# The down-products of a mixture's last two experts, taken in plain f32 instead of from a rounded copy and its remainder

## The diff under test

Of each step's eight experts, the last two (`e` = 6 and 7) have no `high` and no `low` any more: `down` waits for `act` itself, reads `act` as plain f32 with the same weights read as f32, and has four matmuls in place of eight. The other six are as before. The counts of `m_hi` and `m_lo` grow by six a step, and `act` of experts 0 and 1 waits for the down-product that read its buffer in the step before.

```diff
+PAIRED = E0 - 2
...
         def down(s, e):
             n = s * E0 + e
-            pe.wait_ge(sig("m_lo"), n + 1)
+            if e < PAIRED:
+                pe.wait_ge(sig("m_lo"), s * PAIRED + e + 1)
+                parts = [(half, k) for half in (act_hi, act_lo) for k in range(KC)]
+                weight = w2[:, e, :, :]
+            else:
+                pe.wait_ge(sig("m_act"), n + 1)
+                parts = [(act, k) for k in range(KC)]
+                weight = w2[:, e, :, :].bitcast(F32)
             bank = banks.take(pe, "m2", n)
-            parts = [(half, k) for half in (act_hi, act_lo) for k in range(KC)]
             for t in range(PT):
                 for i, (half, k) in enumerate(parts):
-                    last = pe.matmul(bank[:, t * D:(t + 1) * D], half[:, e % 2, k, t * P:(t + 1) * P], w2[:, e, k, :],
+                    last = pe.matmul(bank[:, t * D:(t + 1) * D], half[:, e % 2, k, t * P:(t + 1) * P], weight[:, k, :],
                                      start=i == 0, stop=i == len(parts) - 1)
...
# scalar: high(q, 6) and high(q, 7) of every step are taken out
-                high(q, 6)
-                high(q, 7)
...
-            if back:
-                high(q, 6)
-                high(q, 7)
...
         def low(s, e):
             n = s * E0 + e
-            g.wait_ge(sig("m_hi"), n + 1)
+            g.wait_ge(sig("m_hi"), s * PAIRED + e + 1)
...
                 low(q, 5)
-                low(q, 6)
-                low(q, 7)
...
             v.wait_ge(sig("ul_out"), n + 1)
-            if n >= 2:
-                v.wait_ge(sig("m_lo"), n - 1)
+            if e >= 2:
+                v.wait_ge(sig("m_lo"), s * PAIRED + e - 1)
+            elif s:
+                v.wait_ge(sig("m2_ps"), n - 1)
             v.scalar_tensor_tensor(act[:, e % 2, :, :], gs[:, n % ER, :, :], ...
```

## The program it belongs to

```python
g = jnp.minimum(p1[..., 0::2], LIMIT)
lin = jnp.clip(p1[..., 1::2], -LIMIT, LIMIT)
act = g * jax.nn.sigmoid(ALPHA * g) * (lin + 1.0)
p2 = jnp.einsum('bsei,ehi->bseh', act, mlp2_weight.astype(jnp.float32)) + ...
combined = jnp.einsum('bseh,bse->bsh', p2, combine)
out = (xc + combined.astype(jnp.bfloat16)).astype(x.dtype)
```

## The kernel as it stood

| what | value |
|---|---|
| time, median of 3 runs | 2125.4 us (2123.68 to 2129.94) |
| the profiled execution's own time | 2127.73 us |
| its span in the trace | 2125.9 us |
| PE (TensorE) busy | 1959.0 us, 92% of the span |
| DVE (VectorE) busy | 1382.6 us, 65% |
| ACT (ScalarE) busy | 1030.1 us, 48% |
| POOL (GpSimd) busy | 972.0 us, 46% |
| `act_hi`, ACT, 64 copies | 40.1 us, 628 ns each |
| `act_lo`, POOL, 64 subtractions | 90.4 us, 1417 ns each |

### One profiled run, no edit

The page is one execution under the profiler, slowest core; times in us unless marked ns, Lnnn a source line. Parts: engine busy times, 40 slices in busy tenths (PEclk is TensorE's granted clock), DMA queues, the critical chain, the costliest instruction groups (busy, mean ns, idle before and its releaser), DMA issues.

```text
span 2125.9 us, 53677 instructions
## 1 busy us (share of the span) xinstructions
PE 1959.0 (92%) x22085; PEld 1631.0 (77%) x22085; DVE 1382.6 (65%) x3093; ACT 1030.1 (48%) x2080; POOL 972.0 (46%) x762
## 2 busy tenths in 40 slices
PE   7999999999999999857787689999999999989994
PEld 5677777777777777546676579999999999988883
DVE  6667676767676766558777675555566455456983
ACT  3666666666666665514444444333245234334551
POOL 1555555555555555524444342443433343344441
PEclk9999999999999999979999889999999999999996
DMA  7001020101010101041230120000121000030000
GB/s 256 30 18 48 19 75 18 49 21 51 16 56 11 48 11 41 13 149 40 70 110 11 50 85 8 18 12 13 48 76 52 24 25 18 17 126 26 11 16 16
DMA packets 58787, 95.80 MB, mean 45 GB/s; under 512 B 6520, under 2 KB 51328, under 8 KB 56192
## 3 DMA queue, kind: packets, MB, share of 16 engines
q1 hardware_dynamic: 55696, 84.33, 12.1%
q10 hardware_dynamic: 2848, 8.04, 1.0%
HBM read 69.93 MB, written 22.41 MB: 43 GB/s over the span
## 4 chain that ended last, share of the span: by engine, by line
PE 41%; DVE 6%; issue 4%; POOL 3%; ACT 2%; DMA 1%; SPq 0%; POOLq 0%; DVEq 0%; ACTq 0%
PE psum L262 13%; PE psum L273 9%; PE psum L1936 4%; PE psum L1924 2%; PE psum L1299 2%; PE psum L1312 2%; PE psum L1910 2%; PE psum L2428 2%; PE psum L243 2%; POOL b_act_lo L1443 1%; DVE b_act L1509 1%; PE psum L222 1%; PE psum L2462 1%; ACT e_pr L2567 1%; DMA b_wvals_in<-wvals 1%
## 5 line engine op out<-in xcount | busy, mean ns | idle before, releaser
L811 POOL TENSOR_TENSOR a_sm<-a_sm,a_rsum 128x1024 f32<-128x1024 f32 x256 | 480.2, 1895 | 384.3 <-DVE a_rsum L845 381.9
L833 DVE CUSTOM_DVE_ANT_0 a_sm<-psum,a_strip 128x1024 f32<-128x1024 f32 x256 | 312.1, 1220 | 145.7 <-PE psum L667 145.6
L748 ACT ACTIVATE a_sm<-a_sm,a_mn 128x1024 f32<-128x1024 f32 x256 | 293.9, 1148 | 27.4 <-DVE a_mn L833 26.2
L753 ACT ACTIVATE a_pT<-psum 128x512 f32<-128x512 f32 x256 | 151.6, 592 | 274.7 <-PE psum L680 274.7
L680 PE MATMUL psum<-ident,a_sm 128*128 128x128 f32 x2048 | 275.8, 277 | 5.7 <-POOL a_sm L811 4.5
L680 PEld LDWEIGHTS psum<-ident,a_sm 128*128 128x128 f32 x2048 | 224.4, 141 | 63.2 <-issue 46.3
L695 PE MATMUL psum<-a_pT,a_V 128*64 128x256 f32 x2048 | 249.0, 385 | 0.6 <-ACT a_o L759 0.6
L695 PEld LDWEIGHTS psum<-a_pT,a_V 128*64 128x64 f32 x2048 | 136.1, 136 | 77.3 <-issue 22.1
L840 DVE COPY a_pT<-psum 128x512 f32<-128x512 f32 x256 | 175.0, 684 | 13.3 <-PE psum L680 6.0
L2020 ACT ACTIVATE g_val<-psum 128x512 f32<-128x512 f32 x64 | 38.2, 598 | 216.7 <-PE psum L1936 216.7
L1443 POOL TENSOR_TENSOR b_act_lo<-b_act,b_act_hi 128x512 fp32r<-128x512 f32 x64 | 90.4, 1417 | 107.9 <-ACT b_act_hi L1350 107.9
(11 more groups left out here) (344 smaller groups left out, 4183.9 us busy)
## 6 DMA issues: line engine op xcount, KB each, us to landing
a_strip<-table SPq DMA_DIRECT2D x16, 960.0 KB, 6.6
oT<-a_o SPq DMA_DIRECT2D x64, 128.0 KB, 1.8
b_oT_in<-oT SPq DMA_DIRECT2D x8, 1024.0 KB, 5.4
a_raw<-in_a_wqkv SPq DMA_DIRECT2D x7, 384.0 KB, 3.3
s_x<-in_x_rev SPq DMA_DIRECT2D x4, 512.0 KB, 7.3
b_x_in<-in_x SPq DMA_DIRECT2D x8, 256.0 KB, 5.7
b_w<-in_m_w ACTq DMA_DIRECT2D x1, 2048.0 KB, 10.3
x<-b_x SPq DMA_DIRECT2D x8, 256.0 KB, 2.2
```

The costliest lines, as they stand in the source:

```text
L748: a.activation(sm[:, st % RING, :], sm[:, st % RING, :], ACT.Exp, scale=-1.0, bias=mn[:, at:at + 1], accum_out=rsum[:, at:at + 1]).then_in ...
L753: a.activation(probs(st, 0), psum[:, 4, :].rearrange("p (k q) -> p k q", k=4), ACT.Copy).then_inc(sig("pT_act"), 1)
L811: g.tensor_tensor(sm[:, st % RING, :], sm[:, st % RING, :], rsum[:, at:at + 1].broadcast_to([P, T]), ALU.mult).then_inc(sig("scaled"), 1)
L833: v.tensor_tensor_reduce(out=sm[:, st % RING, :], in0=scores_banks(hl).rearrange("p c n -> p (c n)"), in1=strip[:, pair % 2, hl, qt * P:qt ...
```

## Measured

New time over old: 0.9961, so close to no change.

| | before | changed |
|---|---|---|
| time, median of 5 runs | 2125.89 us (2123.68 to 2129.94) | 2118.42 us (2114.21 to 2121.17) |
| ratio, 95% interval | 1 | 0.9961 (0.9944 to 0.9978) |
| profiled execution: span, mean granted clock | 2125.9 us, 0.967 | 2117.1 us, 0.968 |

A forecast was written before the change was run, and what follows sets the result against it. TensorE was taken to set the mixture's pace, with 51.3 us of waits for GpSimd's subtraction. Steps 2 to 7 gain 6 us, step 8 gains 1.2, step 9 loses 1.3: sum 6, plus 1 for the clock, 2118.5 us, range 2112.5 to 2124.

The forecast's parts named there:

- this saved time: ScalarE's and GpSimd's time saved on copies and subtractions of experts 6 and 7: claimed off the path, adding nothing.
- The end of a step: Steps 2 to 7, `by` to next up-products: 4.25 us instead of 5.24, a gain of 1.0 us a step.
- The single microsecond allowed for the clock: Mixture: shorter TensorE gaps may spare a little of the half-clock stretches, for which 1 us was added.
- The six ends of steps 2 to 7: Mixture, steps 2 to 7: 1.0 us gained at each step's end, 6 us in six steps.
- Step 8: End of step 8: a 2.55 us wait goes, two products grow by 1.3 us, a gain of 1.2 us.
- step 9: End of step 9: down 7 waits for nothing, so the step loses 1.3 us.
- The price of the f32 product: Down-products of experts 6 and 7: about 1.70 us as plain f32 against 1.05 paired, 0.65 us more TensorE each.
- The slower outcome named in the prediction: Mixture: f32 products at half clock, saved waits returning at next step's start, about 2134 us; slower by over 0.3%: chance 0.08.

## Review

### Why the prediction was right, and which of its terms was too small

**The main cause is the wait that went.** In the mixture TensorE sets the pace and, at each step's end, waited for a rounded copy on ScalarE and a subtraction on GpSimd, one after the other. With the wait taken out ahead of two experts' down-products and these kept in their paired form, on older values (the two experts' copies and subtractions are out there too), the kernel took 2099.48 us against 2128.43, ratio 0.9873. The change removes the same wait but pays for it with a dearer product, and so gets 2118.42 us against 2125.89, ratio 0.9961.

**It is not the work taken off ScalarE and GpSimd.** With all copies and subtractions put back, but TensorE not waiting for them, the time was 2118.57 us against 2128.43, ratio 0.9958, as good as without them. The prediction said that this saved time is off the path, and that held.

**The end of a step came out as forecast.** The forecast had 4.25 us in place of 5.24, from the start of `by`, the plain f32 product ahead of the last two down-products, to the next up-products: two f32 down-products without a gap. The trace has 4.22 us, with the pair at 3.43. By the Trainium skill ("FP8 and Floating Point Precision", TensorE Precision Notes) true f32 takes four passes through the array. The rows agree roughly: 0.424 us for a plain f32 matmul of 128x256 (two records of 0.212) against 0.117 for an fp32r one (0.93 us for eight), 3.6 times.

**The whole, 7.5 us against a forecast of 7, hides terms that were too small, and its closeness is in part luck.** In the profiled executions the mixture gained 11.25 us, not 6, and the rest of the span lost 2.4, of which 1.5 lie ahead of the mixture, where nothing was changed. These two executions are 8.8 us apart, the medians 7.5. The single microsecond allowed for the clock was the mis-sized term: the mixture's granted clock went from 0.91 to 0.94, its time at half clock from 54.6 to 37.5 us.

The six ends of steps 2 to 7 gave 8.8 us in place of 6. Steps at nearly the same clock differ by 1.1 us (38.57 and 37.46), which is the forecast's 1.0; steps where before had more half-clock time differ by 2.3 to 2.4 (39.68 at 0.91 against 37.37 at 0.95; 38.57 at 0.96 against 36.14 at 1.00). Step 8 gave 3.6 us in place of 1.2. The wait of 2.55 us went, as forecast, but the twelve matmuls ahead of it took 1.42 us and not 2.77, which they had taken at half clock, and the pair grew by 0.3 us and not 1.3, since one of the two paired products had run at half clock too (3.13 us for both, then 3.45). The sum is 3.6. Together the clock is worth about 5 us here, an estimate: 8.8 less six times 1.02, and 3.6 less 1.2. Only step 9, with no wait to remove, paid as forecast, 1.1 us against 1.3.

**The price of the f32 product was right, but what it costs the kernel depends on what is around it.** The forecast had its extra time at 0.65 us a product. Without the waits the two products take, from the first one's start to the next work's, 3.45 us as plain f32 and 2.13 us as paired, 0.66 us a product; a step at full clock takes 36.14 against 34.62 us, and the whole kernel 19 us more (2118.57, with the copies put back, against 2099.48), with what the clock adds. With the waits left in place, plain f32 for the two experts changed nothing that shows, 2129.17 us against 2128.43, ratio 1.0003 (0.9990 to 1.0016): down 6 grew into the wait behind it, and four of five steps ran at full clock and took 37.7 us where they had taken 38.2 to 39.7 at 0.96 or 0.91. In its profile the mixture took 307.8 us against 308.9 and 310.6 in two profiles of before, and the rest of the span 1821.8 against 1817.0 and 1814.2.

**The slower outcome named in the prediction didn't occur.** It had the f32 products falling into half clock, and the saved waits coming back at the next step's start, for about 2134 us (eight losses of 1.3 us on 2125.4 would be 2135.8). In the changed kernel's profile all eight pairs took 3.62 us by their matmul records, and none fell in a half-clock stretch. Nor do the waits come back: the stretch from the first up-product to `ay`, 3.38 us after the change (1093.62 to 1097.00) and 3.18 before, has no wait of TensorE, `ay` follows without one, and the norm on VectorE begins 0.5 us ahead of `ay` in both kernels.

**What stays open is how much of the total is the clock.** Filling the waits of the kernel before with idle matmuls shortened the mixture by 7.1 us, in two profiles out of two, and left the kernel's time as it was, ratio 1.0004 (0.9990 to 1.0017): the stages behind it took 876.4 and 876.5 us, against 869.5 and 869.7 in the two profiles of before. They had 6.6 us more at half clock each time (56.5 and 60.0 against 49.9 and 53.4). At half clock a microsecond loses at most half of itself, so this is up to 3.3 of the 7 us, an estimate. Why more of it falls there, and where the remainder comes from, the runs don't show. So the clock's share is shown for the mixture and not for the sum.

### What to carry to other kernels

Where the pacing engine waits for a chain of helpers, a dearer instruction of its own that needs no helper can win, and the sum is simple: the waits that go, less the extra time of the product at the engine's measured pace; apply it only where there is a wait, since step 9 had none and lost 1.1 us. The helpers' saved time counts for nothing if they weren't the ones that pace. Before trusting a saving of a few us in one stage, look at the granted clock of that stage and at the length of the rest: the mixture's clock was worth about 5 us here, and the rest of the span took 1808.3 to 1823.8 us in eight profiles, though its code is the same.

### What the hardware showed that was not expected

TensorE's clock fell to half in every one of the steps 2 to 7 before the change, where its longest wait for the subtraction was 2.1 us and it was busy for 31 of 38.6 us. The Trainium skill ("TensorE: Matmul & The Clock Gate", What's actually happening) says that the throttled level is the default and that activity releases it. The steps agree in part: with 1.3 to 1.4 us more of work at the end of each, four of five had no half-clock time with the f32 products and the waits kept (37.7 us), and four and two of five with the idle matmuls (37.0 us). But less waiting did not always mean less half clock: the changed kernel waited 38.6 us for the subtraction, the one with f32 products and the waits kept 46.9 us, and yet four of five steps of the changed kernel had half-clock time, against one of five. What decides between them stays open.

VectorE's product of two SBUF tensors for expert 7 took 1.01 to 1.02 us with GpSimd's subtraction beside it and 0.68 us without. By the Trainium skill ("GPSIMD Engine Reference", Specifications) GpSimd shares its SBUF interfaces with VectorE, and instructions with two SBUF inputs contend; these rows agree. It cost nothing here: with the copies kept, the product was done 0.35 us before TensorE came to it.

Single runs of the kernel before lay between 2117.5 and 2136.7 us, more than twice the change's gain, and runs with a higher mean clock tended to be the faster ones.
